# Two neighbouring image rows in each partition: 4 KB pieces in place of 2 KB in a wavelet mixing kernel

**Profiler page.** One profiled execution on the slowest core, in us unless ns is written; L12 is line 12 of the kernel. 1 busy time (PEld: TensorE's weight loads), 2 busy tenths in 40 slices (PEclk: granted clock), 3 DMA queues, 4 the chain that ended last, 5 costly groups with the idle time before them and its releaser, 6 DMA issues.

```text
span 2209.3 us, 30374 instructions
## 1 busy us (share of the span) xinstructions
PE 1991.7 (90%) x10288; PEld 830.3 (38%) x10288; DVE 942.7 (43%) x1723; ACT 443.7 (20%) x1007; POOL 3.6 (0%) x7
## 2 busy tenths in 40 slices
PE   8999999999999944799989889889889889889886
PEld 3344343443434334444433333333333333333332
DVE  2222222222222399655544444444444444444443
ACT  2222222222222211212112112112112112112110
POOL 0000000000000000000000000000000000000000
PEclk9999999999999955899999999999999999999998
DMA  9999999999999776599999999999999999999999
GB/s 383 408 363 353 363 342 370 345 363 353 346 363 350 266 263 226 169 387 404 408 409 409 409 409 409 409 409 409 409 409 409 408 409 409 409 409 409 409 408 386
DMA packets 406628, 827.08 MB, mean 374 GB/s; under 512 B 12752, under 2 KB 13520, under 8 KB 406608
## 3 DMA queue, kind: packets, MB, share of 16 engines
q1 hardware_dynamic: 406608, 826.80, 99.6%
HBM read 558.32 MB, written 268.44 MB: 374 GB/s over the span
## 4 chain that ended last, share of the span: by engine, by line
DMA 46%; PE 42%; SPq 5%; issue 4%; DVE 3%; DVEq 0%; ACT 0%; ACTq 0%
DMA out<-x_sb 45%; PE ps L327 21%; PE ps L337 7%; PE ps L349 5%; PE ps L451 5%; SPq L278 5%; DVE both L642 2%; PE ps L441 1%; DMA x_sb<-x 1%; PE ps L365 1%; PE ps L407 1%; DVE both L647 0%; PE ps L431 0%; SPq L273 0%; DVEq L642 0%
## 5 line engine op out<-in xcount | busy, mean ns | idle before, releaser
L451 PE MATMUL ps<-spread,const 128*128 128x512 f32 x2048 | 941.0, 602 | 112.4 <-DVE x_sb L671 112.4
L671 DVE TENSOR_TENSOR x_sb<-ps,x_sb 128x1024 f32<-128x1024 f32 x500 | 592.0, 1220 | 670.1 <-DMA x_sb<-x 598.9
L451 PEld LDWEIGHTS ps<-spread,const 128*128 128x128 f32 x2048 | 372.3, 189 | 680.8 <-issue 401.4
L327 PE MATMUL ps<-x_sb,const 128*64 128x512 f32 x2048 | 494.3, 604 | 8.7 <-DMA x_sb<-x 8.7
L570 ACT COPY spread<-ps 84x512 f32<-84x512 f32 x256 | 148.8, 581 | 970.7 <-PE ps L441 970.3
L621 DVE COPY work<-ps 128x80 f32<-128x80 f32 x256 | 61.8, 241 | 560.3 <-PE ps L337 560.3
L441 PE MATMUL ps<-const,pick 128*84 128x512 f32 x512 | 261.3, 592 | 0.7 <-issue 0.7
L490 ACT COPY work<-ps 128x512 f32<-128x512 f32 x256 | 150.0, 586 | 537.5 <-PE ps L327 537.5
L327 PEld LDWEIGHTS ps<-x_sb,const 128*64 128x64 f32 x2048 | 129.8, 136 | 205.3 <-issue 189.2
L337 PEld LDWEIGHTS ps<-const,work 128*128 128x128 f32 x1024 | 107.0, 140 | 207.6 <-issue 206.1
L337 PE MATMUL ps<-const,work 128*128 128x128 f32 x1024 | 167.7, 286 | 0.4 <-ACT work L490 0.3
(11 more groups left out here) (20 smaller groups left out, 219.4 us busy)
## 6 DMA issues: line engine op xcount, KB each, us to landing
x_sb<-x SPq DMA_DIRECT2D x498, 1024.0 KB, 12.6
out<-x_sb SPq DMA_DIRECT2D x250, 1024.0 KB, 13.2
both<-w_full SPq DMA_DIRECT2D x30, 896.0 KB, 4.7
work<-x SPq DMA_DIRECT2D x6, 1024.0 KB, 9.3
out<-work SPq DMA_DIRECT2D x6, 1024.0 KB, 12.8
both<-w_rest SPq DMA_DIRECT2D x6, 224.0 KB, 2.5
const<-consts SPq DMA_DIRECT2D x1, 912.0 KB, 4.7
```

The costliest lines, as they stand in the source:

```text
L327: last = nc.tensor.matmul(ps[64 * j:64 * j + 64, p], const[:, AH + 64 * k:AH + 64 * k + 64], x_sb[:, c, k], start=k % 2 == 0, stop=k % 2 == 1)
L451: last = nc.tensor.matmul(ps[:, 2 + k], const[:, SH + P * k:SH + P * k + P], spread[:, p], start=True, stop=True)
L671: nc.vector.tensor_tensor(part, ps[:, 2 + 2 * half:4 + 2 * half], part, ALU.add).then_inc(added[half], 1)
```

**Timings so far.**

| | before |
|---|---|
| time, median of 3 | 2210.77 us |
| span of the profiled execution | 2209.3 us |
| TensorE busy | 1991.7 us (90%) |
| VectorE busy | 942.7 us (43%) |
| ScalarE busy | 443.7 us (20%) |
| DMA packets | 406608 on the one queue, 826.80 MB |
| mean rate | 374 GB/s |

**Task.**

```python
yl, yh = _dwt2(x, _LEVEL)
yl_out = jnp.einsum('bixy,ioxy->boxy', yl, w_yl)
yh_out = yh[:-1] + [jnp.einsum('bicxy,iocxy->bocxy', yh[-1], w_yh)]
return _idwt2(yl_out, yh_out)
```

**Patch.** Partition p holds rows 2p and 2p + 1 of the upper half of the image in its chunks 0 and 1, and rows 256 + 2p and 257 + 2p in its chunks 2 and 3. These two rows are neighbours in HBM and in the partition, so an image transfer is 256 pieces of 4 KB where it was 512 pieces of 2 KB. The host orders the columns of the height matrices to match. The instructions of the engines stay as they are.

```diff
+def chunk_rows(k):
+
+    return SIZE // 2 * (k // 2) + k % 2 + 2 * np.arange(P)
...
-        rows = slice(k * P, (k + 1) * P)
+        rows = chunk_rows(k)
         first = SHIFT * (k // 2)
...
-    c[:ROWS, SH:SH + SIZE] = s.reshape(SIZE, ROWS).T
+    for k in range(CHUNKS):
+        c[:ROWS, SH + P * k:SH + P * k + P] = s.reshape(SIZE, ROWS)[chunk_rows(k)].T
...
-    x_rows = x.rearrange("b i (c p) w -> (b i) p c w", p=P)
-    out_rows = out.rearrange("b i (c p) w -> (b i) p c w", p=P)
+    x_rows = x.rearrange("b i (j p r) w -> (b i) p j (r w)", p=P, r=2)
+    out_rows = out.rearrange("b i (j p r) w -> (b i) p j (r w)", p=P, r=2)
+
+    def paired(image):
+        return image.rearrange("p (j r) w -> p j (r w)", r=2)
...
-                    sp.dma_start(x_sb[:, c], x_rows[SLOTS * t + c]).then_inc(x_loaded[c], 16)
+                    sp.dma_start(paired(x_sb[:, c]), x_rows[SLOTS * t + c]).then_inc(x_loaded[c], 16)
...
-                sp.dma_start(out_rows[first + c], x_sb[:, c]).then_inc(x_stored[c], 16)
+                sp.dma_start(out_rows[first + c], paired(x_sb[:, c])).then_inc(x_stored[c], 16)
...
-                sp.dma_start(x_sb[:, c], x_rows[first + c]).then_inc(x_loaded[c], 16)
+                sp.dma_start(paired(x_sb[:, c]), x_rows[first + c]).then_inc(x_loaded[c], 16)
```

More of the change, by code:

```diff
@@ L225, in _ @@
             for c in range(SLOTS):
-                sp.dma_start(x_sb[:, c], x_rows[c]).then_inc(x_loaded[c], 16)
+                sp.dma_start(paired(x_sb[:, c]), x_rows[c]).then_inc(x_loaded[c], 16)
             with sp.Fori(1, TURNS) as t:
@@ L241, in load_early @@
             def load_early(e):
-                sp.dma_start(early[e], x_rows[IMAGES - 2 * SLOTS + e]).then_inc(early_loaded[e], 16)
+                sp.dma_start(paired(early[e]), x_rows[IMAGES - 2 * SLOTS + e]).then_inc(early_loaded[e], 16)
             for c in range(WBUFS):
@@ L288, in _ @@
                     sp.wait_ge(added[1], SLOTS + c + 2)
-                    sp.dma_start(out_rows[IMAGES - 2 * SLOTS + c], early[c]).then_inc(early_stored, 16)
+                    sp.dma_start(out_rows[IMAGES - 2 * SLOTS + c], paired(early[c])).then_inc(early_stored, 16)
                 else:
```

**Forecast.** TensorE was taken to bound the kernel up to about 750 us (0 us saved) and transfers the last stage, where 3% of 1275 us is 38 us: 2210.8 - 38 = 2173 us, range 2150 to 2203 us.

**Outcome.** Change in run time: -1.7%.

| | before | after |
|---|---|---|
| time, median | 2211.07 us (4 runs) | 2175.05 us (4 runs) |
| ratio after / before | | 0.9834, 95% interval 0.9821 to 0.9847 |
| span of the profiled execution | 2209.3 us | 2173.1 us |
| DMA packets | 406608 | 212048 |

The change saves 36.0 us, 1.7%. The spans differ by 36.2 us. Of the busy times none differs by more than 2 us (TensorE 1991.7 and 1989.9 us, VectorE 942.7 and 943.9 us), so what was saved is waiting.

What follows compares the result with a forecast made beforehand.

Steps and rivals of the forecast that it cites:

- the cost of a piece: Last stage: a transfer piece costs time beyond its bytes; halving 32 pieces would give 0.13 us of 2.56 us.
- the last stage: Stretch where transfers set the pace, flat 409 GB/s from 1100 to 1600 us; 38 us saved there.
- the first stage: Up to about 750 us: TensorE sets the pace, cheaper loads end no wait, 0 us saved.
- the 3%: Last stage: likeliest saving on image transfers, between bounds of 0 and 5%; 38 us.
- 8 ns a piece: Fastest weight and image loads compared: about 0.19 us goes to additional pieces, 32 and not 8 per engine.
- 1275 us: Last stage: 498 image transfers of 2.56 us each, the time to which the percentage saved applies.
- The bound of 0%: Last stage: lowest saving considered; if the flat rate is a limit of bytes alone, time stays at 2210 us.
- TensorE's idle tenth: Last stage: TensorE works 449.37 of 500.00 us, which leaves room for the 38 us gain.
- strongest rival: Longer pieces alternate loads and stores more coarsely; rate falls 1% below 409 GB/s, 2224 us; chance of slower 0.06.

**Why the prediction was right.**

**What was saved: the cost of a piece.** The prediction said that transfers set the pace in the last stage, and that what could come back there is what a piece costs beyond its bytes. It was so. From about 1000 us to the last 5 us of the span the DMA engines are busy without a gap (their share is 1.05 before the change, 1.03 after), and an image transfer was 512 pieces of 2 KB. With 256 pieces of 4 KB the flat rate rose from 409 to 421 GB/s. With 128 pieces of 8 KB it was 427 GB/s and the kernel took 2161.4 us; with the same four neighbouring rows in each partition but a gap behind each row that cuts them back to pieces of 2 KB it was 409 GB/s and 2213.5 us. The rates of 2 KB and 4 KB pieces give an engine that takes 75.6 ns for 2 KB of bytes and about 4.5 ns for each piece, and from these two numbers the 427 GB/s of 8 KB pieces was forecast before it was measured. The main cause of the 36.0 us is this: about 498 image transfers in the last stage, each 16 pieces an engine shorter, 498 x 16 x 4.5 ns = 36 us. The page "DMA: Bandwidth & Descriptors" of the Trainium skill, in its section "Why small descriptors are slow (HBM only)", gives a fixed overhead of about 3 cycles for a packet inside the DMA engine; if these are cycles of the 850 MHz of its section "Where 436 GB/s comes from", that is, as an estimate, 3.5 ns. The rates measured here give 4.5 ns, and that is the figure to go by. Which part of an engine spends this time no run here shows.

**Where: the last stage alone.** The prediction counted nothing for the first stage, since TensorE is busy there for all of the stretch, and it was so: 350.00 of 350 us before and after, and the two kernels reach the last stage within 1 us of each other. The last stage went from 1291.3 to 1254.1 us. Between 300 and 325 us image loads land in 4.9 us where they took 7.2 us, and no engine waited for one there.

**How much: the 3% came out, the way to it did not hold.** That the forecast of 2173 us lies 2 us from the measured 2175.05 us is in part luck. The step that was off in size is the cost of a piece. The prediction took it from the fastest landings of a weight load (7 KB rows, 4.3 us) and of an image load (2 KB pieces, 5.1 us) as 8 ns a piece, or 5% of a transfer; it then said that neither transfer ran alone and took 3% from between 0 and 5%. Measured were 4.5 ns and 2.9%. Carried through, 8 ns would have given 5% of 1275 us, 64 us. By its own working the 8 ns were a least value, as the time of the weight load was scaled by bytes as a whole; the 3% was a choice below it, and not worked out. The bound of 0% that the prediction names would be 2211 us, which its range, up to 2203 us, leaves out. After the change the fastest image load landed in 4.7 us, 0.4 us sooner, where sixteen pieces fewer at 4.5 ns account for 0.07 us: landing times of transfers that share the engines hold other things beside the pieces, and can't price one.

**Room on TensorE.** The prediction held that TensorE's idle tenth leaves room for a faster stream. It did: in a stretch of 500 us TensorE's busy time rose from 449.4 to 465.0 us and the idle time ended by VectorE's addition before the output matmuls fell from 112.4 to 78.6 us over the span. With 8 KB pieces TensorE is busy for 470.1 us, still not the bound.

**The way to the other side.** The prediction's strongest rival was that longer pieces let loads and stores alternate more coarsely and lower the rate. They don't up to 8 KB: the rate rose each time. What 8 KB pieces did lose lies at the end of the span: the last 10 us moved only 210 and 21 GB/s, which costs some 5 us more than with 4 KB pieces, out of about 17 us that the rate gives. The same four rows in each partition in pieces of 2 KB end in a similar way (346 and 28 GB/s), so the length of the pieces is at most a part of it.

**Direction and issue.** With only the loads in 4 KB pieces the kernel took 2192.9 us, with only the stores 2194.2 us; the two savings, 18.8 and 17.5 us, add up to the whole. SyncE's issue of a store and a refill fell from 3.97 to 0.77 us with the change, and that is not the cause: it was 1.40 us with only the loads in 4 KB pieces and 2.68 us with only the stores, and both kernels ran at 415 GB/s.

**What to carry to other kernels.**

Where the DMA engines are busy without a gap and the rate is flat, count the pieces: joining neighbouring rows in a partition raised a stream of 1 MB transfers by 2.9% (2 to 4 KB) and by another 1.4% (4 to 8 KB); of the first step half came from the loads and half from the stores. With 4 KB pieces it costs only a reordering of constants on the host; the kernel with 8 KB pieces leaves the matrices as they are and doesn't compute the reference's output, and what it would take to do so was not tried. The gain is worth something only in the stage that transfers bound; elsewhere a transfer that lands sooner is waited for by nobody. Take the price of a piece from steady rates at two piece sizes, not from the landing times of transfers that overlap others.

**What the runs showed that was not expected.**

- In a stage with a DMA share of 1.02, where no engine waited for a transfer, 4 KB pieces cut the median landing time of an image load from 7.2 to 4.9 us and the share to 0.95, far more than 4.5 ns a piece explains. With only the stores in 4 KB pieces it stayed at 7.3 us, with only the loads it was 4.7 us. It isn't the size of the pieces alone: with four neighbouring rows in each partition in pieces of 2 KB it was 5.9 us. So which rows a transfer takes changes how soon a load lands in that stage, while it left the flat rate of the last stage at 409 GB/s. Why was not tried.
- SyncE spent 2230 ns on the issue of a store and 1737 ns on that of a load when both had 512 pieces, and 378 and 390 ns when both had 256. The length doesn't follow the transfer's own pieces: with only the stores in 4 KB pieces, a store of 256 pieces took 2288 ns and a load of 512 pieces 390 ns. Whether an issue waits for pieces that are still queued, no run isolates.
- Pieces of 8 KB leave the last 10 us of the span to few engines (DMA share 0.50, then 0.05), where 4 KB pieces have a share of 0.56 in the last 5 us and 1.04 before. The same four rows in 2 KB pieces have 0.89, then 0.07.
